# Eight-core local-attention layers on Trainium2: the queries' reciprocal norm moved from the query rows to the score maxima and the exponentials, with a new order of the local stages

### What is the reference?

```python
def l2norm(t):
    return t / jnp.clip(jnp.linalg.norm(t, axis=-1, keepdims=True), 1e-12)

# local attention: HEADS = 8, DIM_HEAD = 64, WINDOW = 64, QK_SCALE = 8, two layers
h = shift_token(x)
q, k, v = jnp.split(h @ wqkv, 3, axis=-1)
q = l2norm(q) * qs
k = l2norm(k) * ksc
q, k = rotary_xpos(q, k)        # q*cos*scale + rotate_half(q)*sin*scale; k likewise with 1/scale
sim = jnp.einsum('bhwid,bhwjd->bhwij', bq * QK_SCALE, bk)
sim = jnp.where(mask, -jnp.finfo(sim.dtype).max, sim)
attn = jax.nn.softmax(sim, axis=-1)
o = jnp.einsum('bhwij,bhwjd->bhwid', attn, bv)
x = x + o @ wo
# then shift_token, layer norm, a gated GELU block (w1, w2), and its sum with x
```

### What was edited?

POOL no longer multiplies the rotated queries by their reciprocal norm (`norm_q` is gone), and PE turns them as soon as sine and cosine parts are added. The scores are therefore larger by the norm of the query row. The row maxima are taken from these scores, a new small DVE stage `scale_max` multiplies the negated maxima (128x4) by the reciprocal norms, and the exponential on ACT takes the reciprocal norm as its scale and the scaled maximum as its bias. The mask value becomes -1e25. The Newton step now waits for the exponentials of two steps before, since they read the same buffer. The tables of the order are all drawn anew; only a few of their lines are shown.

```diff
-MASKED = -1e30
+MASKED = -1e25
...
-    norm_q=(9.33, 22.09, 29.07, 38.49, 44.83, 60.48, 80.78, 88.11, 106.95, 110.17),
...
-    qT=(11.12, 24.25, 29.71, 41.44, 50.34, 63.99, 85.99, 90.76, 110.32, 113.93),
+    qT=(8.46, 20.43, 28.21, 41.74, 50.04, 61.69, 85.69, 90.26, 109.22, 113.63),
...
+    scale=((18.55, 18.59), (25.85, 26.35), (34.45, 35.86), (45.49, 46.94), (55.91, 57.13), (66.88, 68.55), (89.87, 91.42), (96.93, 97.23), (112.96, 113.90), (118.30, 121.41)),
...
+        q_norm = lambda t, h: rinv[:, t.two, 0, :].rearrange("p (c s) -> p s c", s=2)[:, h, :]
...
             def turn_heads(t, name, i):
-                pe.wait_ge(unit_done[i], t.n + 1)
+                if name == "qT":
+                    pe.wait_ge(added_done[0], t.n + 1)
+                else:
+                    pe.wait_ge(k_unit, t.n + 1)
...
             def exp(t, h):
                 bank = bank_s[h]
-                act.wait_ge(max_done[h], t.n + 1)
+                act.wait_ge(max_scaled[h], t.n + 1)
...
                     ex = act.activation(probs[:, t.two, h, p, :], bank.data[:, p * P:(p + 1) * P], ACT.Exp,
-                                        bias=neg_max[:, t.two, h, p:p + 1], accum_out=sums[:, t.two, h, p:p + 1])
+                                        scale=q_norm(t, h)[:, p:p + 1], bias=shift_max[:, t.two, h, p:p + 1], accum_out=sums[:, t.two, h, p:p + 1])
...
                 dve.wait_ge(newton_step, t.n * 3 + 2)
-                wait(dve, unit_done[0], t.n - 1)
+                if t.n >= 2:
+                    for h in range(2):
+                        bank_s[h].wait_read(dve, t.n - 2)
...
+
+            def scale_max(t, h):
+                dve.wait_ge(max_done[h], t.n + 1)
+                dve.tensor_tensor(shift_max[:, t.two, h, :], neg_max[:, t.two, h, :], q_norm(t, h), ALU.mult).then_inc(max_scaled[h], 1)
...
-            def norm_q(t):
-                pool.wait_ge(added_done[0], t.n + 1)
-                pool.wait_ge(newton_step, t.n * 3 + 3)
-                pool.tensor_tensor(rot[:, t.two, 0], rot[:, t.two, 0], rinv[:, t.two, 0, :, None].to_broadcast([P, LH, LD]), ALU.mult).then_inc(unit_done[0], 1)
```

More of the change, by code:

```diff
@@ L920 @@
 TILE_AT = dict(
[L921 to L932, removed]
@@ L933 @@
-    sum_k=(7.07, 11.29, 19.36, 27.12, 38.56, 58.71, 77.64, 88.32, 100.66, 110.93),
-    rnorm=(8.02, 13.02, 19.04, 27.23, 38.22, 59.92, 79.43, 88.65, 104.20, 112.12),
-    newton=(8.33, 13.63, 22.16, 29.06, 40.03, 61.83, 81.44, 88.66, 104.64, 112.83),
-    norm_q=(9.33, 22.09, 29.07, 38.49, 44.83, 60.48, 80.78, 88.11, 106.95, 110.17),
-    norm_k=(13.31, 18.63, 28.11, 42.87, 50.84, 62.43, 82.79, 92.99, 105.50, 114.29),
-    qT=(11.12, 24.25, 29.71, 41.44, 50.34, 63.99, 85.99, 90.76, 110.32, 113.93),
@@ L939 @@
[L939 to L944, removed]
@@ L945 @@
-    proj=(34.44, 40.77, 48.29, 64.87, 71.54, 82.32, 111.10, 112.08, 125.56, 127.53),
-    x_out=(34.76, 44.25, 49.47, 69.25, 72.92, 84.60, 113.08, 113.38, 124.54, 129.41),
-    gate_x=(36.46, 36.70, 42.29, 72.37, 77.42, 91.71, 115.89, 116.94, 125.66, 126.43))
-HALF_AT = dict(
[L950 to L955, removed]
@@ L957 @@
-GROUP_AT = dict(
[L958 to L968, removed]
+    q=(-0.37, 7.08, 10.80, 20.34, 26.50, 51.13, 75.82, 78.95, 92.49, 100.07),
@@ new lines @@
+    k=(0.19, 8.47, 10.50, 21.25, 30.41, 54.25, 76.50, 82.32, 93.55, 105.24),
+    v=(6.65, 9.86, 14.07, 25.83, 38.50, 57.04, 77.85, 86.42, 97.47, 102.95),
+    q_out=(1.70, 6.94, 16.79, 20.21, 27.33, 54.00, 73.79, 79.29, 94.50, 100.67),
+    k_out=(3.57, 8.23, 14.88, 26.61, 32.72, 54.85, 75.57, 82.80, 97.09, 109.43),
+    v_out=(4.92, 10.33, 17.09, 27.25, 40.99, 67.31, 78.90, 87.52, 103.07, 105.74),
+    rot_q=(-4.00, 8.77, 16.30, 23.75, 32.19, 53.97, 76.26, 83.59, 95.58, 100.68),
+    rot_k=(-1.12, 10.60, 15.55, 25.23, 36.51, 56.78, 76.49, 84.83, 97.86, 108.24),
@@ new lines @@
+    sin_q=(-14.84, 14.16, 24.62, 31.36, 41.80, 54.83, 75.32, 84.14, 96.98, 103.11),
+    sin_k=(1.83, 10.44, 10.86, 34.27, 45.22, 57.97, 78.80, 85.71, 98.45, 108.26),
+    add_q=(7.01, 19.25, 29.70, 33.67, 44.78, 57.36, 76.67, 84.88, 100.53, 105.96),
+    add_k=(8.12, 17.14, 27.19, 38.57, 48.27, 58.58, 79.86, 93.29, 100.54, 109.57),
+    sum_k=(8.27, 11.99, 18.57, 26.02, 38.56, 57.08, 79.78, 87.53, 100.13, 112.33),
+    rnorm=(7.62, 13.82, 17.89, 27.63, 38.22, 60.49, 78.22, 87.55, 104.20, 113.22),
@@ new lines @@
+    newton=(8.33, 13.63, 21.86, 28.76, 40.03, 60.83, 81.44, 90.29, 104.64, 112.97),
+    norm_k=(13.31, 18.63, 26.76, 42.87, 51.34, 62.43, 83.09, 92.99, 105.50, 113.99),
+    qT=(8.46, 20.43, 28.21, 41.74, 50.04, 61.69, 85.69, 90.26, 109.22, 113.63),
+    kT=(11.10, 15.96, 27.75, 43.53, 52.34, 60.15, 83.00, 91.34, 106.21, 114.00),
+    qT_out=(10.63, 26.20, 31.44, 43.88, 51.58, 64.93, 85.86, 89.30, 110.42, 115.69),
+    kT_out=(13.95, 20.11, 27.49, 45.17, 53.53, 63.67, 84.33, 93.48, 108.15, 115.54),
@@ new lines @@
+    score=(11.26, 26.22, 31.73, 45.23, 55.31, 65.14, 87.93, 95.72, 111.10, 118.36),
+    weigh=(26.25, 34.47, 44.13, 59.06, 70.62, 78.15, 102.35, 108.34, 120.98, 125.48),
+    o_out=(34.14, 39.13, 47.21, 62.06, 70.43, 78.89, 105.73, 113.31, 128.01, 130.59),
+    proj=(34.44, 39.98, 48.09, 64.09, 71.54, 83.83, 109.82, 113.58, 124.66, 126.13),
+    x_out=(35.06, 44.55, 50.27, 68.65, 73.50, 85.10, 112.78, 113.59, 127.14, 129.04),
+    gate_x=(31.86, 36.80, 44.29, 69.77, 82.42, 90.71, 119.00, 119.01, 125.86, 125.87))
@@ new lines @@
+HALF_AT = dict(
+    maximum=((16.60, 18.56), (25.42, 26.32), (34.41, 35.83), (45.46, 46.91), (53.99, 57.11), (66.45, 68.42), (89.84, 90.27), (96.60, 96.94), (112.83, 113.07), (118.08, 119.50)),
+    scale=((18.55, 18.59), (25.85, 26.35), (34.45, 35.86), (45.49, 46.94), (55.91, 57.13), (66.88, 68.55), (89.87, 91.42), (96.93, 97.23), (112.96, 113.90), (118.30, 121.41)),
+    exp=((17.32, 17.90), (27.26, 29.00), (34.33, 34.64), (48.61, 48.62), (58.77, 61.09), (68.17, 72.82), (89.66, 93.78), (99.98, 99.99), (114.35, 116.37), (118.98, 121.26)),
+    divide=((19.43, 22.28), (26.77, 31.84), (37.78, 41.12), (47.82, 52.88), (60.22, 62.73), (69.37, 72.70), (93.23, 93.76), (98.88, 100.14), (114.34, 118.88), (120.43, 123.23)),
+    share=((23.98, 23.99), (33.66, 33.68), (41.89, 41.90), (53.30, 57.26), (59.52, 63.80), (67.28, 73.21), (94.53, 95.67), (101.20, 104.88), (110.94, 111.83), (111.84, 117.83)),
+    turn=((20.73, 25.72), (31.21, 34.01), (39.97, 43.26), (54.41, 58.92), (59.87, 62.49), (72.43, 76.06), (97.52, 100.08), (102.05, 104.08), (118.46, 118.73), (120.59, 124.16)),
+    turn_out=((22.97, 24.03), (33.54, 34.72), (43.17, 45.12), (53.98, 57.12), (63.12, 64.65), (73.51, 74.48), (98.66, 99.33), (101.48, 105.98), (119.62, 121.47), (123.32, 124.47)))
@@ new lines @@
+GROUP_AT = dict(
+    turn_x=(39.07, 50.71, 76.04, 91.99, 113.93, 128.53),
+    turn_x_out=(37.65, 52.64, 74.18, 94.12, 115.99, 133.40),
+    turn_x_shift=(39.53, 52.04, 73.57, 93.73, 114.38, 129.26),
+    mean=(39.66, 52.33, 76.63, 94.75, 116.03, 128.62),
+    cen=(39.78, 52.89, 76.48, 95.03, 116.70, 131.36),
+    cen2=(38.39, 54.13, 75.73, 98.48, 117.35, 134.81),
+    var=(39.87, 56.74, 78.01, 96.45, 118.59, 129.58),
+    rstd=(39.20, 56.10, 78.21, 99.18, 119.63, 137.10),
+    hn=(43.32, 57.61, 80.18, 98.95, 122.84, 131.38),
+    down=(48.73, 71.31, 90.63, 111.30, 134.45, 137.91),
+    r_out=(47.31, 72.25, 91.41, 113.43, 139.49, 144.55))
@@ L970 @@
 SHARE_AT = dict(
-    up=((42.39, 48.05), (60.04, 63.62, 69.67), (81.50, 85.44, 87.58), (102.11, 104.38), (123.61, 125.79, 131.55), (132.38, 134.04, 134.51)),
-    gelu=((45.64, 55.75), (61.84, 67.48, 74.27), (82.37, 84.61, 96.58), (106.97, 107.38), (129.57, 131.04, 132.15), (137.54, 140.71, 142.71)),
-    hidden=((45.99, 47.21), (63.04, 66.38, 68.75), (80.10, 88.00, 89.16), (102.31, 108.24), (123.62, 127.44, 135.01), (135.98, 139.83, 140.08)))
+    up=((43.39, 46.35), (59.05, 61.39, 68.18), (81.50, 83.94, 87.88), (100.95, 105.19), (123.61, 125.79, 129.45), (132.38, 133.75, 136.31)),
@@ L975 @@
+    gelu=((46.04, 58.75), (61.24, 66.78, 68.27), (81.57, 85.42, 95.08), (104.83, 104.98), (129.57, 131.04, 133.95), (140.54, 140.55, 143.71)),
+    hidden=((41.19, 45.81), (60.94, 65.78, 67.05), (81.40, 85.00, 87.56), (100.81, 108.25), (126.62, 129.05, 132.91), (133.68, 135.33, 137.08)))
 LOAD_AT = dict(
-    load=(-11.12, 4.55, 11.50, 50.62, 71.61, 91.16),
-    load_out=(0.81, 3.69, 15.37, 49.45, 73.14, 91.30),
-    load_shift=(-6.79, 4.19, 16.30, 50.49, 72.57, 93.24))
+    load=(-16.82, 6.05, 11.11, 50.22, 71.61, 91.16),
@@ L980 @@
+    load_out=(-6.89, 4.49, 16.80, 50.05, 72.84, 90.20),
+    load_shift=(-13.49, -3.02, 18.64, 50.39, 72.57, 93.24))
 ROWS_AT = dict(
-    rows=(-4.60, 6.40),
-    raw=(1.50, 6.20))
+    rows=(-5.60, 3.60),
+    raw=(1.50, 5.80))
 SHIFT_AT = dict(
-    shift=(7.60, 9.90),
-    shift_add=(7.90, 11.80))
+    shift=(7.07, 9.10),
+    shift_add=(7.80, 13.00))
 HIDDEN_GROUPS = [[(0,), (1, 2), (3, 4)], [(0,), (1, 2), (3, 4)]]
@@ L1067, in local_layers @@
```

(14 more changed lines are left out.)

### What does the profiler show before the change?

The page is one execution under the profiler, slowest core; times in us unless marked ns, Lnnn a source line. Parts: engine busy times, 40 slices in busy tenths (PEclk is TensorE's granted clock), DMA queues, the critical chain, the costliest instruction groups (busy, mean ns, idle before and its releaser), DMA issues.

```text
span 273.5 us, 6899 instructions; the slowest of 8 cores (271.2 to 273.5 us)
## 1 busy us (share of the span) xinstructions
PE 243.9 (89%) x2577; PEld 164.3 (60%) x2577; DVE 189.9 (69%) x406; ACT 169.0 (62%) x455; POOL 172.6 (63%) x186
## 2 busy tenths in 40 slices
PE   8999999999999999859978887887989898978993
PEld 8776554544554555727745466656847554756873
DVE  3748788989898874696596676594588676656322
ACT  2374566774675765044536876768758779766750
POOL 8003899999999986052597688486178587655200
PEclk9999999999999999998998999999999999999999
DMA  7797000000000000001100110100101101200001
GB/s 174 189 312 266 4 0 2 4 0 2 2 2 0 4 2 2 2 1 38 38 2 0 42 38 4 40 2 6 34 1 38 41 4 26 53 6 2 0 2 38
DMA packets 4256, 9.77 MB, mean 36 GB/s; under 512 B 880, under 2 KB 1808, under 8 KB 3968
## 3 DMA queue, kind: packets, MB, share of 16 engines
q1 hardware_dynamic: 4224, 9.33, 12.5%
HBM read 6.41 MB, written 0.29 MB: 25 GB/s over the span
## 4 chain that ended last, share of the span: by engine, by line
PE 62%; ACT 11%; DVE 11%; issue 7%; POOL 5%; DMA 1%; ACTq 0%; DVEq 0%; POOLq 0%
PE bank_a L1167 8%; PE bank_s L581 6%; PE bank_o L592 6%; PE bank_s L582 5%; POOL sums L912 4%; PE pair L544 4%; ACT local_probs L1338 3%; PE bank_f L1256 3%; PE bank_ol L1220 3%; PE bank_p L121 3%; PE bank_sc L1197 3%; PE bank_f L1266 2%; PE bank_p L1206 2%; PE bank_t L1182 2%; PE bank_a L1229 2%
## 5 line engine op out<-in xcount | busy, mean ns | idle before, releaser
L705 ACT ACTIVATE probs<-bank_s 128x464 f32<-128x464 f32 x80 | 41.4, 556 | 24.5 <-PE bank_s L582 23.2
L759 DVE TENSOR_REDUCE neg_max<-pair 116x1 f16<-116x1024 f32 x40 | 47.5, 1223 | 7.3 <-PE pair L545 6.9
L1510 POOL TENSOR_TENSOR local_rot_sin<-local_qk,rope_l 128x256 f32<-128x256 f32 x40 | 29.4, 761 | 19.4 <-ACT local_qk L1307 19.4
L912 POOL TENSOR_TENSOR sums<-sums,probs 128x580 f32<-128x580 f32 x25 | 35.4, 1417 | 3.6
L1338 ACT ACTIVATE local_probs<-bank_sc,local_neg_max 128x128 f32<-128x128 f32 x80 | 28.2, 369 | 14.5 <-DVE local_neg_max L1431 14.5
L1167 PE MATMUL bank_a<-ffn,rows_hT 128*128 128x512 f32 x60 | 33.0, 644 | 4.3 <-DVE local_rot L1395 3.0
L1525 POOL TENSOR_TENSOR local_probs<-local_probs,local_rsum 128x512 f32<-128x512 f32 x20 | 21.4, 1070 | 23.0 <-DVE local_rsum L1436 23.0
L581 PE MATMUL bank_s<-q,k 128*128 128x116 f16 (+1 forms) x128 | 30.8, 290 | 0.2 <-ACT probs L705 0.2
L582 PE MATMUL bank_s<-q,k 128*128 128x116 f16 (+1 forms) x128 | 30.7, 286 | 0.0
L1516 POOL TENSOR_TENSOR local_rot<-local_rot,local_rot_sin 128x512 f32<-128x512 f32 x20 | 25.3, 1275 | 0.7 <-DVE local_rot L1395 0.3
L912 POOL TENSOR_TENSOR sums<-probs 128x580 f32<-128x580 f32 x16 | 22.8, 1423 | 1.9 <-POOL sums L912 0.3
(11 more groups left out here) (212 smaller groups left out, 579.3 us busy)
## 6 DMA issues: line engine op xcount, KB each, us to landing
ffn<-in_ffn SPq DMA_DIRECT2D x2, 1668.0 KB, 17.2
v_mix<-v_now SPq DMA_DIRECT2D x20, 128.0 KB, 2.3
mla_vo<-in_mla_vo SPq DMA_DIRECT2D x1, 644.0 KB, 7.4
rope<-in_rope SPq DMA_DIRECT2D x1, 640.0 KB, 19.5
early<-in_early SPq DMA_DIRECT2D x1, 322.0 KB, 3.9
x<-in_x_own SPq DMA_DIRECT2D x1, 320.0 KB, 3.5
mla_qk<-in_mla_qk SPq DMA_DIRECT2D x1, 260.0 KB, 5.9
wmod<-in_wmod SPq DMA_DIRECT2D x1, 256.0 KB, 6.0
```

What stands on the lines that cost most here:

```text
L705: act.activation(out, of, ACT.Exp).then_inc(exp_done, 1)
L759: dve.tensor_reduce(neg_max[0:T, u % 2, t:t + 1], pair.data[0:T, :], AX.X, ALU.max, negate=True).then_inc(pair.free, 1)
L912: pool.tensor_tensor(sums[:, u % 2, n, :], before, probs[:, t, :], ALU.add).then_inc(sum_step, 1)
L1510: pool.tensor_tensor(rot_sin[:, t.two, i, :, to], qk[:, t.two, i, :, of], g.rope_l[:, t.l, t.t:t.t + 1, 2 + i, to].to_broadcast([P, LH, ha ...
```

### How fast was the old version?

| | us |
|---|---|
| time, median of 3 runs | 276.99 |
| lowest, highest of them | 276.37, 281.72 |
| profiled execution, its own time | 275.31 |
| span of its slowest core (core 2) | 273.5 |
| spans of the other cores | 271.2 to 273.2 |

### What was expected?

PE was taken to set the pace from 124 us on, leaving part of its idle time to win. 277.0 us, less 2.8 for freer POOL and new order, plus 1.0 for added work: about 275.2 us, between 271.5 and 278.5.

### Did it help?

Change in run time: +1.6%.

| | before | changed |
|---|---|---|
| time, median of 4 runs each, same chip | 276.68 us | 280.44 us |
| lowest, highest | 275.49, 281.72 | 279.81, 280.91 |
| ratio, 95% interval | | 1.0155 [1.0123, 1.0188] |
| span of the slowest core in the profile | 273.5 us | 278.6 us |

What follows compares the result with a forecast made beforehand.

Steps and rivals of the forecast that it cites:

- the sum: Whole kernel: 277.0 - 2.8 + 1.0, about 275.2 us.
- 2.8 us less for a freer POOL and a new order: From 124 us on: earlier sines, sums and divisions, and queries' transposes filling PE gaps, win 1 to 4 us.
- 1.0 us more for the added work: Between row maximum and exponential: each handover costs ACT about 0.25 us; perhaps 1 us reaches the end, mostly in the last two steps.
- twenty small DVE products of 128x4: On DVE between row maximum and exponential: priced at the reciprocal's 173 ns each, 3.5 us in all.
- strongest way to a slower kernel: Before every exponential: scaled maxima add 20 times 0.25 us to ACT's waits, unhidden, without gains elsewhere; 282 us, nearly 2% slower.
- the rival: Scaled maxima before every exponential, unhidden by the new order: 282 us; slower by over 2% was given 0.04.
- the removed multiply gives nothing directly: On POOL: ten multiplies of 1130 ns, 11.3 us in all, go, but no engine waits for them.
- the indirect gain: From 124 us on: freer POOL and queries' transposes in PE gaps win 1 to 4 us, from waits of 2.6 and 5.5 us.

### Why was the prediction wrong?

The prediction was 275.2 us, a small gain; the kernel took 280.44 us, 1.55% more than before [1.23%, 1.88%].

**The main cause: the exponential's scale, read from memory, which the sum did not have.** The prediction added up 277.0 us before, 2.8 us less for a freer POOL and a new order, and 1.0 us more for the added work. It priced the added work as twenty small DVE products of 128x4 (negated row maximum times reciprocal norm) and took the exponential as unchanged. That step failed. In the changed kernel each of the 80 exponentials takes 456 ns and no longer 369, so ACT does 7.0 us more, and it does so between row maximum and probabilities. With that one operand taken back (constant scale and unscaled maximum; the product, the wait for it and the new order kept; the norm thus left out of the softmax) the kernel took 277.15 us, a ratio of 1.0031 to the kernel before [0.9995, 1.0066]. The ratio was 1.0155 with it. That is 3.3 of the lost 3.8 us by the medians, 1.24 of the 1.55% by the ratios. In the other direction, the kernel before with only a column of ones as the exponential's scale took 278.24 against 276.56 us, with the same step from 369 to 459 ns.

**The product was priced too low, by the wrong instruction.** The prediction took 173 ns from the reciprocal of the same shape and let about 1 us reach the end. The reciprocal kept its duration beside a running POOL instruction (177 to 181 ns); the product ran until POOL's instruction ended: 161 to 1096 ns when put alone into the kernel before, 265 on average in the changed kernel. Alone in the kernel before, the product cost some 5 us in cores of equal clock, and 6 to 8 us in time (282.82 and 284.60 against 276.56). The prediction named the scaled maximum in front of every exponential, 20 times 0.25 us and 282 us in all, as its strongest way to a slower kernel. At the old order that place and that amount were right: ACT's waits for the maxima grew by 5.3 us (19.8 against 14.5). What the rival left out is again the exponential and the clock. In the changed kernel ACT waits 6.3 us for the scaled maxima, where it waited 17.7 us with the same operations under the old order; what the product still costs there no run measured.

**That the removed multiply gives nothing directly was right, and the indirect gain was real but small.** Nothing waited for the multiply of the queries in the kernel before, and POOL's free time became waiting (41.7 us for the reciprocals of the sums, 23.0 before). The new order does need the multiply gone: with the old operations under it, PE sits idle 6.5 us for that multiply. The prediction gave 1 to 4 us for the freed POOL and the new order, 2.8 in its sum. The changed kernel with the old exponential is 1.2 us under the kernel before at equal clock, products included. In time this doesn't show, as the clock takes it back (its slowest core runs at 0.969 to 0.981). So at equal clock the exponential's 1.7 to 2.0 us and the 1.2 us gained by everything else leave the changed kernel 0.5 to 0.8 us over the kernel before.

**Operations and order can't be judged apart, and the prediction took the order only as a possible gain.** The operations alone under the old order took 288.27 us against 275.71, the new order with the old operations 284.66. With both, a core at a clock of 0.986 to 0.988 takes 274.2 us, and with the operations under the old order 282.4: the new order thus gives back some 8 of the 12.6 us that the operations cost. How far an order carries over to other durations can't be read from the waits of the kernel before.

**The granted clock was not in the sum.** At equal clock a core of the changed kernel is only 0.5 to 0.8 us over before. The time is that of the slowest of eight cores, and that one now runs at a mean clock of 0.969 or 0.975 (278.7 and 277.7 us), where before it was at 0.980 to 0.988 (275.2 and 273.4 us). Two places are seen in the trace. One is from 121 to 131 us: two cores (granted clock 0.55 and 0.52) stay at 1.2 GHz nearly the whole time, and twelve one-column matmuls now stand where a projection of 512 columns stood. Four other cores with the same order have 1.00 there, so the order makes the stretch possible and not certain. Moving just this group ahead in the kernel before made the stretch and cost 0.8% [0.48%, 1.10%]; moving it back in the changed kernel removed the stretch from all cores, but the slowest core lost clock in later stretches and the time was 278.72 us, ratio 1.0118 [1.0071, 1.0166], which overlaps the changed kernel's. So the stretch is shown, and its share of the 3.8 us is not settled. A shorter one (granted clock 0.66 to 0.68) also stands in one core each of the kernels with the product alone and with the exponential alone, both under the old order.

The other place is between 183 and 190 us, in all eight cores: PE had been idle for 3.27 us, waiting for the normed rows of the feed-forward block, and in most cores started the next matmuls at the lower clock. From 180 to 200 us the granted clock is 1.00 in all eight cores of the kernel before and 0.91 in all eight of the changed one; core 2 of each (stretch, length; busy us of PE, PEld, DVE, ACT, POOL; granted clock, DMA share, GB/s):

```profile
180.00:200.00 20.00, 17.47 (x205) 13.18 (x204) 13.14 (x31) 14.84 (x49) 10.54 (x11) 1.00 0.07 15
```

```profile
180.00:200.00 20.00, 16.31 (x169) 12.79 (x170) 13.28 (x30) 14.93 (x46) 6.42 (x7) 0.91 0.06 14
```

The lines of core 3 of the changed kernel (start, us, instruction; in brackets the idle time before it and what ended that):

```profile
180.90 0.60 PE L1211 MATMUL bank_p<-early,local_probs 128*128 128x128 f32 x4
184.77 2.04 PE L1261 MATMUL bank_f<-local_hn,ffn 128*128 128x256 f32 x4 [3.27 <-DVE local_hn L1478]
```

```profile
189.42 1.03 PE L1261 MATMUL bank_f<-local_hn,ffn 128*128 128x256 f32 x4
```

Four matmuls of the same form take 2.04 us after the gap and 1.03 us a little later. This gap also stands in the changed kernel with the old exponential (3.20 us) and under the new order with the old operations (2.94 us), so it comes with the new order. But a low clock there doesn't need this order: the product alone under the old order widens another gap of PE at this place from 1.07 to 2.37 us, and five of its eight cores have 0.91 from 180 to 200 us. No run removed either gap alone, so what they cost is open. The exponential and the clock are not independent causes: at equal clock the exponential accounts for about 2 us of the 3.3 that its removal gave, and the rest came with a better clock of the slowest core.

### What carries over to other kernels?

Moving a per-row factor from a big multiply on an idle engine into "free" operands of other instructions is not free: count each instruction that gets a new memory operand, and look which engine the multiply is taken from. Price a small instruction by one of its own kind, with what runs beside it on other engines, and not by another of the same shape. With several cores, read each core's span beside its clock and compare cores of equal clock before explaining a per cent.

### What did the runs show of the hardware that was not expected?

- A scale read from memory costs an ACT exponential of 128x128 87 to 90 ns (369 to 456 ns, 459 ns with ones), with a bias that was read from memory already.
- A DVE product of two 128x4 tensors in the state buffer took 161 to 165 ns where no POOL instruction was running, and was stretched to the end of a POOL instruction where one was (up to 1109 ns over all cores of the kernel with the product alone, each of the 77 long ones ending 16 to 25 ns after it); the reciprocal, with one input, took 177 to 181 ns beside POOL. A second input can't be the whole difference: the clip of the sums of squares, a tensor-scalar instruction on 128x16 with one tensor input, went from 0.16 to 1.05 us in the same way. What exempts the reciprocal no run separated. The Trainium skill, page "VectorE: DVE Perf Modes", section "Two Vector instructions with no wait between them", says that the second of two state-buffer inputs is read through an interface shared with GpSimd; the stretched products (1096 against 161 ns) fit that, while the stretched clip has no second tensor input.
- The granted clock stayed at 1.2 GHz through ten microseconds in which PE was busy 9.6 (clock 0.51, 30 matmuls, twelve of them of one column), and with the same group of twelve behind one more projection it did not. Each step of about 0.006 in a core's mean clock goes with 1.0 to 1.3 us of span (kernel before: 271.1 at 1.0, 272.4 at 0.994, 273.4 at 0.988).
